# Turning a mixed weight matrix by VectorE blocks and small SBUF transfers instead of TensorE transposes, and reordering the rests of a merged layer

**Profiler page.** How to read it: one execution, slowest core, us unless ns; L and a number is a source line. 1 busy time by engine, 2 the same in 40 slices (tenths; PEclk the granted TensorE clock), 3 DMA queues, 4 the chain that set the end, 5 groups by cost and what they waited for, 6 DMA issues and landing times.

```text
span 497.9 us, 6496 instructions
## 1 busy us (share of the span) xinstructions
PE 491.8 (99%) x2196; PEld 405.6 (81%) x2196; DVE 353.9 (71%) x573; ACT 174.7 (35%) x272; POOL 2.2 (0%) x8
## 2 busy tenths in 40 slices
PE   7999999999999999999999999999999999999997
PEld 6788887888888888888888888888888888888885
DVE  4887998568676878675768678765866764666664
ACT  5646232325342333234443323332434122333330
POOL 0010000000000000000000000000000000000000
PEclk9999999999999999999999999999999999999999
DMA  8833422221313102311323110313222200130001
GB/s 288 351 97 111 136 78 85 91 101 63 128 64 105 43 0 68 122 63 64 126 71 119 42 42 17 110 63 126 63 82 107 81 26 1 63 121 6 0 1 42
DMA packets 9953, 41.94 MB, mean 84 GB/s; under 512 B 1744, under 2 KB 1744, under 8 KB 9936
## 3 DMA queue, kind: packets, MB, share of 16 engines
q1 hardware_dynamic: 8208, 37.79, 21.8%
q10 hardware_dynamic: 1728, 3.93, 2.3%
HBM read 39.62 MB, written 2.10 MB: 84 GB/s over the span
## 4 chain that ended last, share of the span: by engine, by line
PE 95%; DVE 3%; DMA 1%; issue 1%; SPq 0%; DVEq 0%
PE act_ps L211 10%; PE act_ps L213 9%; PE lin_ps L211 9%; PE lin_ps L213 9%; PE act_ps L212 9%; PE lin_ps L212 9%; PE out_ps L213 8%; PE out_ps L211 8%; PE out_ps L212 8%; PE aux_ps L211 1%; PE aux_ps L213 1%; PE aux_ps L212 1%; DMA w_raw<-w_dram 1%; PE aux_ps L372 1%; PE aux_ps L381 1%; PE aux_ps L386 1%
## 5 line engine op out<-in xcount | busy, mean ns | idle before, releaser
L457 ACT ACTIVATE act_out<-act_ps 128x512 f32<-128x512 f32 x96 | 57.4, 598 | 254.7 <-PE act_ps L213 247.3
L513 DVE SCALAR_TENSOR_TENSOR hid_f<-act_out,cur_mix,lin_ps 128x512 f32<-128x512 f32 x64 | 47.9, 748 | 73.2 <-PE lin_ps L213 73.2
L526 DVE TENSOR_TENSOR hid_l<-hid_f,hid_h 128x512 fp32r<-128x512 f32 x112 | 77.6, 693 | 3.9
L432 DVE TENSOR_TENSOR ring_l<-raw,ring_h 128x768 fp32r<-128x768 f32 x80 | 76.1, 951 | 0.1
L426 ACT ACTIVATE ring_h<-raw 128x768 fp32r<-128x768 f32 x80 | 66.8, 838 | 0.0
L524 DVE CAST hid_h<-hid_f 128x512 fp32r<-128x512 f32 x112 | 47.9, 427 | 4.6
L211 PE MATMUL act_ps<-x_h,ring_h 128*128 128x512 f32 x128 | 50.7, 396 | 0.0
L213 PE MATMUL act_ps<-x_l,ring_h 128*128 128x512 f32 x128 | 49.9, 390 | 0.0
L211 PE MATMUL lin_ps<-x_h,ring_h 128*128 128x512 f32 x128 | 49.9, 390 | 0.0
L213 PE MATMUL out_ps<-hid_l,ring_h 128*128 128x512 f32 x128 | 49.8, 389 | 0.0
L212 PE MATMUL act_ps<-x_h,ring_l 128*128 128x512 f32 x128 | 49.8, 389 | 0.0
(11 more groups left out here) (180 smaller groups left out, 805.9 us busy)
## 6 DMA issues: line engine op xcount, KB each, us to landing
raw<-w_dram SPq DMA_DIRECT2D x44, 768.0 KB, 4.4
w_raw<-w_dram SPq DMA_DIRECT2D x4, 512.0 KB, 7.1
out_dram<-out_sb ACTq DMA_DIRECT2D x8, 256.0 KB, 2.0
x_f<-x_dram ACTq DMA_DIRECT2D x3, 512.0 KB, 4.1
x_f<-x_dram SPq DMA_DIRECT2D x2, 256.0 KB, 9.0
const_sb<-consts_dram SPq DMA_DIRECT2D x1, 258.0 KB, 6.8
out_sb<-consts_dram ACTq DMA_DIRECT2D x1, 256.0 KB, 2.8
const_sb<-consts_dram SPq DMA_DIRECT2D x1, 256.0 KB, 7.8
```

What stands on the lines that cost most here:

```text
L432: eng.tensor_tensor(l, src, h.bitcast(F32), ALU.subtract).then_inc(weight_split, 1)
L457: nc.scalar.activation(act_out[:, par, :], act_ps[par][:, :], ACT.Gelu_apprx_tanh).then_inc(act_done, 1)
L513: ins = nc.vector.scalar_tensor_tensor(out=hid_f[:, par, :], in0=act_out[:, par, :], scalar=cur_mix[:, e:e + 1], in1=lin_ps[par][:, :], op ...
L526: nc.vector.tensor_tensor(hid_l[:, buf, :], hid_f[:, par, :], hid_h[:, buf, :].bitcast(F32), ALU.subtract).then_inc(hid_split, 1)
```

**Timings so far.**

| | kernel before |
|---|---|
| time, median of 3 runs | 499.9 us |
| the profiled execution's own time | 499.87 us |
| span of the trace | 497.9 us |
| TensorE matmuls | 491.8 us busy, 99% of the span |
| VectorE | 353.9 us, 71% |
| ScalarE | 174.7 us, 35% |
| chain of waits | TensorE 95%, VectorE 3%, DMA 1%, issue 1% |
| DMA | 41.94 MB, mean 84 GB/s; 1744 packets under 512 B |
| granted TensorE clock | full in all 40 slices |

**Task.**

```python
# x: 4 batches x 512 tokens x 256 features, float32; cond_8: 4 x 8
def _L0_cond_ref(x, y, weight, mask, bias):          # 8 matrices mixed by y, masked
    w_bot = jnp.einsum('bg,got->bot', y, weight * mask[None])
    return jnp.einsum('bnt,bot->bno', x, w_bot) + bias
def _L1_cond_ref(x, w, W_base, b_base, As, Bs):      # base layer plus 8 LoRA pairs of rank 16
    out = jnp.einsum('btc,oc->bto', x, W_base) + b_base
    h = jnp.einsum('btc,erc->bter', x, As)
    return out + jnp.einsum('bter,eor,be->bto', h, Bs, w) * 2.0
# _L2: the expert of argmax(cond_8): silu(x Wu + bu) * (x Wg + bg), then Wd, hidden size 512
# _L3: two of eight experts, weighed, plus a shared one: gelu(x Wg) * (x Wu), then Wd, hidden 1024
x = x + _L0_cond_ref(x, cond_8, ...)
x = x + _L1_cond_ref(x, cond_8, ...)
x = x + _L2_cond_ref(x, cond_8, ...)
x = x + _L3_cond_ref(x, cond_8, ...)
```

**Patch.** The mixture of the later batches is no longer transposed by TensorE and copied back by ScalarE. VectorE turns it in blocks of 32x32 into w0_blocks, and SyncE's queue issues 16 transfers within SBUF, each moving one of the 16 block positions (32 partitions x 4 x 128 bytes) to its place in w0_t. They stand in the queue after the sixth chunk of the pass and ahead of the loads for layer 2. The merged product moves from slot 12 to slot 14, the apply products from 16 to 17, and the rest of the merged weights (low_weff) is made one slot behind the product instead of two. Behind the apply products VectorE first makes both rests straight from PSUM and then writes both full results x_f; TensorE waits for the full results only ahead of layer 2's first down product.

```diff
--- before.py
+++ after.py
@@ -58,13 +58,15 @@
 AT_COPY_X = 0
 AT_LOAD_X = 3
 AT_X0 = 5
-AT_W1, AT_TURN, AT_PROD, AT_APP = 1, 10, 12, 16
+AT_W1, AT_PROD, AT_APP = 1, 14, 17
 W0_STEPS = G + 1
 W0_AT = {1: range(0, 1), 2: range(1, 2), 3: range(2, 3), 4: range(3, 4), 5: range(4, 5), 6: range(5, 6),
          7: range(6, 8), 8: range(8, W0_STEPS)}
 AT_L2_END = STREAM.index(("layer2", U2 - 1)) + LAG + 1
 
 
+BLOCK = 32
+BLOCKS = P // BLOCK
 C_A, C_B, C_AT = 0, D, 2 * D
 LORA = 2 * D
 C_MASK = 0
@@ -115,6 +117,7 @@
         w1_more = sb("w1_more", [P, B - 1, KD * D])
         w1_f = sb("w1_f", [P, KD * D])
         w0_t = sb("w0_t", [P, KD, KD, P])
+        w0_blocks = sb("w0_blocks", [P, KD, D])
         weff_f = w0_sum
         weff_h, weff_l = sb("weff_h", [P, KD, D], F32R), sb("weff_l", [P, KD, D], F32R)
         from_b0 = sb("from_b0", [P, B])
@@ -167,6 +170,7 @@
         b0_lora_done, from_b0_done = sem("b0_lora_done"), sem("from_b0_done")
         a_turned, a_t_stored = sem("a_turned"), sem("a_t_stored")
         w0_turned, w0_t_stored = sem("w0_turned"), sem("w0_t_stored")
+        blocks_turned, blocks_moved = sem("blocks_turned"), sem("blocks_moved")
         bias_summed, front_bias_done = sem("bias_summed"), sem("front_bias_done")
         w0_step, prod_done, app_done = sem("w0_step"), sem("prod_done"), sem("app_done")
         weff_added, weff_high, weff_split = sem("weff_added"), sem("weff_high"), sem("weff_split")
@@ -367,7 +371,10 @@
 
         def merged_products(pe, b, m, ps, w1):
 
-            pe.wait_ge(w0_t_stored, KD * b + m + 1)
+            if isinstance(b, int) and b == 0:
+                pe.wait_ge(w0_t_stored, m + 1)
+            elif m == 0:
+                pe.wait_ge(blocks_moved, 16 * BLOCKS * BLOCKS * b)
             for k in range(KD):
                 last = nc.tensor.matmul(ps[:, m * D:(m + 1) * D], w0_t[:, m, k, :],
                                         w1[:, k * D:(k + 1) * D], start=k == 0, stop=k == KD - 1)
@@ -481,10 +488,6 @@
                 nc.scalar.activation(xf_h[:, 1, m, :], aux_ps[m][:, :], ACT.Identity,
                                      bias=front_bias_at(m, b)).then_inc(x_high, 1)
 
-        def store_w0_t(act, b, m, ps):
-            act.wait_ge(w0_turned, KD * b + m + 1)
-            nc.scalar.activation(w0_t[:, m, :, :], ps[:, m * D:(m + 1) * D], ACT.Copy).then_inc(w0_t_stored, 1)
-
         def high_weff(act, b, k):
             act.wait_ge(weff_added, KD * b + k + 1)
             nc.scalar.activation(weff_h[:, k, :], weff_f[:, k, :], ACT.Copy).then_inc(weff_high, 1)
@@ -538,10 +541,12 @@
 
             for m in range(KD):
                 dve.wait_ge(x_high, x_no(b, 1, m) + 1)
+                nc.vector.scalar_tensor_tensor(
+                    out=xf_l[:, 1, m, :], in0=aux_ps[m][:, :], scalar=front_bias_at(m, b),
+                    in1=xf_h[:, 1, m, :].bitcast(F32), op0=ALU.add, op1=ALU.subtract).then_inc(x_split, 1)
+            for m in range(KD):
                 nc.vector.tensor_scalar(x_f[:, m, :], aux_ps[m][:, :], front_bias_at(m, b), None, ALU.add)\
                     .then_inc(x_updated, 1)
-                dve.wait_ge(x_updated, update_no(b, 1, m) + 1)
-                low_part(1, m).then_inc(x_split, 1)
 
         def first_front_low(dve, m):
 
@@ -598,6 +603,12 @@
                     add_group(s, every).then_inc(w0_step, 1)
                 else:
                     apply_mask(every).then_inc(w0_step, 1)
+
+        def turn_blocks(dve, b):
+
+            dve.wait_ge(w0_step, w0_no(b, W0_STEPS))
+            nc.vector.transpose(w0_blocks.rearrange("p m o -> p (m o)"), w0_sum.rearrange("p m o -> p (m o)"))\
+                .then_inc(blocks_turned, 1)
 
         def w0_lead(dve, groups):
 
@@ -708,6 +719,17 @@
                 j = C2 + c
                 load_chunk(0, 0, j, w3[G * C3 + c, :, :], j >= RAW)
 
+            def move_blocks(b):
+
+                sp.wait_ge(blocks_turned, b + 1)
+                for i in range(BLOCKS):
+                    for c in range(BLOCKS):
+                        src = w0_blocks.rearrange("p m (k o) -> p (m k) o", o=P)
+                        dst = w0_t.rearrange("p m k o -> p (m k) o")
+                        sp.dma_start(dst[c * BLOCK:(c + 1) * BLOCK, :, i * BLOCK:(i + 1) * BLOCK],
+                                     src[i * BLOCK:(i + 1) * BLOCK, :, c * BLOCK:(c + 1) * BLOCK])\
+                            .then_inc(blocks_moved, 16)
+
             sp.wait_ge(ids_found, B)
             L2_AFTER = (1, C3 // 2 - 1)
 
@@ -719,6 +741,7 @@
                         load_chunk(LEAD, b, j, w3[bass.ds(e3 * C3 + c, 1), :, :], True)
                         j += 1
                         if (e, c) == L2_AFTER and not last:
+                            move_blocks(b)
                             load_layer2(LEAD, b, j, b + 1)
                             j += C2
 
@@ -779,9 +802,6 @@
                 streamed = [s for s, (kind, _) in enumerate(stream) if kind != "shared"]
                 for s in range(len(stream) + LAG):
                     if stream is STREAM:
-                        if s == AT_TURN:
-                            for m in range(KD):
-                                turn_w0(pe, m, aux_ps[0], w0_no(b + 1, W0_STEPS))
                         if s == AT_PROD:
                             pe.wait_ge(w1_added, b + 1)
                             for m in range(KD):
@@ -819,6 +839,8 @@
                         if d == 0:
                             pe.wait_ge(x3_copied, b + 1)
                             pe.wait_ge(w1_stored, B - 1)
+                        if kind == "layer2" and i == 0:
+                            pe.wait_ge(x_updated, update_no(b + 1, 1, KD))
                         if kind == "layer2":
                             down_products(pe, unit_no(b, d), (U2 + d) % HID, *w, aux_ps, i == 0, i == U2 - 1, l2_half)
                         else:
@@ -919,10 +941,6 @@
                             load_x(b + 1)
                         if s == AT_X0:
                             input_high(act, b + 1)
-                        if s == AT_TURN + 1:
-                            act.wait_ge(w0_turned, KD * (b + 2))
-                            for m in range(KD):
-                                store_w0_t(act, b + 1, m, aux_ps[0])
                         if s == AT_PROD + 1:
                             for k in range(KD):
                                 high_weff(act, b + 1, k)
@@ -1080,10 +1098,12 @@
                             dve.wait_ge(cur_copied, b + 2)
                         if s in W0_AT:
                             w0_steps(dve, b + 1, W0_AT[s])
+                            if s == max(W0_AT):
+                                turn_blocks(dve, b + 1)
                         if s == AT_X0 + 1:
                             for k in range(KD):
                                 input_low(dve, b + 1, k)
-                        if s == AT_PROD + 2:
+                        if s == AT_PROD + 1:
                             for k in range(KD):
                                 low_weff(dve, b + 1, k)
                         if s == AT_APP + 1:
```

**Forecast.** TensorE was taken to bound the kernel, with 95% of the chain of waits on it. Savings of 0.93 + 2 x 0.46 = 1.85 us, additions off the path, gave 498.1 us, 8 times in 10 between 497.6 and 499.5.

**After the run.** The edit hardly moved the run time (-0.37%).

| | before | after |
|---|---|---|
| time, median of 7 runs each | 499.9 us (499.53 to 500.55) | 498.23 us (497.6 to 498.74) |
| ratio after / before | | 0.9963, 95% interval 0.9953 to 0.9973 |
| span of the trace | 497.9 us | 495.5 us |
| TensorE matmuls | 491.8 us, 2196 | 490.9 us, 2184 |
| VectorE, ScalarE | 353.9, 174.7 us | 355.7, 173.1 us |

The kernel is 0.37% faster, 1.7 us. The 12 matmuls that are missing are the transposes, four in each of three passes.

What follows compares the result with a forecast made beforehand.

Steps and rivals of the forecast that it cites:

- the main cause: All three passes: only what leaves TensorE's stream shortens the time, here the group of four transposes in each pass.
- Its sum: TensorE's time saved around the transposes, by distances between starts: 0.93 + 2 x 0.46 = 1.85 us.
- a wait of TensorE for the mask product: First pass, at the transposes: TensorE also waits for the mask product, so 0.93 us goes there against 0.46 in others.
- VectorE's block transpose: VectorE, gapless 72 to 79 us: 0.7 us added; low part for slot 11 ends near 80.0, wanted at 80.3.
- the transfers' chain: SyncE's queue, first pass: sixteen transfers take 5.4 + 3.5 us, landed near 87 us; product in slot 14 near 92.5.
- The landing: End of the small transfers: 3.5 us assumed, taken from the bias load, which landed after 3.5.
- a way to a slower kernel: Slot 14, every pass: transfers over 0.9 us each make TensorE wait, about 507 us; slower by over 0.2%: 0.11.
- the rests of the merged layer: Ahead of layer 2: one slot later but two short passes instead of four, ending about 1 us before they are wanted.

**Why the prediction was right, and which steps missed.**

The prediction said 498.1 us, and 498.23 was measured. That the two lie within 0.13 us is in part luck, as the seven runs spread from 497.6 to 498.74; the lengths of the passes are the closer test. By them the main cause is the one it named: in a kernel in which TensorE has no gap, the transposes of the later batches' mixture were taken out of its stream. With them put back on TensorE and all else of the change kept, the three passes took 120.05, 119.34 and 119.36 us, those of the kernel before (120.04, 119.35, 119.35), against 119.13, 118.85 and 118.85 with the change: the whole 1.91 us. A pass is the time from TensorE's first product for one batch to its first for the next.

- Its sum was 1.85 us: 0.93 in the first pass and 0.46 in each of the two others, read from the distance between the last product ahead of the transposes and the third one behind them. The passes became 0.91, 0.50 and 0.50 us shorter. Reading distances between starts was right; the transposes' busy rows (0.60 to 0.66 us for a group) or the wait row (0.27 us) would each have given another number. The second and third passes gained 0.04 us more than the sum had because it measured only to the third product: the next ones still stood 0.23 to 0.24 us apart where 0.227 is the ordinary step. The first gained 0.02 less than it had.
- It took what the first pass gains beyond the others, 0.47 us by its sum, for a wait of TensorE for the mask product. With the transposes put back on TensorE two slots later, where nothing is waited for, the first pass was 0.41 us shorter than with them in the former slot: the wait, shown as 0.27 to 0.29 us in the rows, costs 0.41. The transposes themselves cost 0.49 to 0.51 us in each pass, 1.5 us of the 1.9.
- It held VectorE's block transpose to be free at an estimated 0.7 us, with 0.3 us to spare in the first pass. The transpose took 0.71 us, and the low part of the next unit's weights, which VectorE makes behind it, was ready 0.3 us before its use. With the block transposes and the transfers left out altogether (the later batches then take the first batch's mixture) the passes stayed the same to 0.01 us.
- The step that missed is the size of the transfers' chain. It took the bias load's issue, 0.34 us, for one of the sixteen and came to 8.9 us from the first issue to the last landing, which left 5.5 us ahead of the merged product in the first pass. An issue took 0.60 us and came every 0.68, so the chain took 12.1 us and 3 us were left (5.3 in the second pass). The outcome did not turn on it, but the margin in the first pass was little more than half of what was stated. The landing was overestimated, 3.5 us against 1.8.
- It named a way to a slower kernel: if each transfer costs over 0.9 us, TensorE waits for them ahead of the merged product. They came every 0.68 us, so it wasn't taken, but the mechanism is real: with the product two slots earlier TensorE waited 4.85, 2.86 and 2.81 us for the transfers, and the kernel took 513.3 us beside 499.71. The price put on that way, 507 us at 3 us a pass, was the wait alone. Behind the longest wait TensorE's granted clock was 0.50, the product took 3.8 us instead of 1.9, and the passes grew by 17.8 us for 10.5 us of waits.
- It said that the rests of the merged layer, which VectorE now makes ahead of the full results, would be ready about 1 us before layer 2 wants them. They were, at 120.06 against 121.11 in the first pass. What it did not price is that this order is a condition of the gain: with the former order kept, the passes were 0.77, 0.78 and 0.78 us longer, 2.3 us in all, and the kernel took 499.87 us beside 499.57. Later slots and new order together bring nothing, as the kernel with the transposes put back shows; the order makes up for the later slot of the apply products, which was moved with the later product, and that for the transfers. Whether the apply products could have stayed in their former slot, with the former order, wasn't tried.

The Trainium skill, page "VectorE: DVE Perf Modes", section "Rules for kernel authors", advises TensorE for a 128x128 transpose where the result may lie in PSUM. Here leaving TensorE gained 1.9 us, since TensorE was the engine without a gap, and the other engines had the time.

**What to carry to other kernels.**

Where one matmul starts every 0.23 us without a gap, price what leaves or enters TensorE's stream by the distance between starts, not by busy time, and expect a wait to cost more than the profile shows (here 0.41 us for 0.27 to 0.29, and 0.77 for 0.48). A way around the bottleneck engine that goes over many small transfers is paid in the queue's issue time: count the issues, take their time from a transfer of the same shape, and move the consumer behind the last landing. When that pushes later steps back, look for the next deadline (here the rests ahead of layer 2), because missing it by half a microsecond in each pass cost more here than the whole gain.

**What the runs showed of the hardware.**

- The issue of a transfer of 32 partitions x 4 x 128 bytes took 0.60 us on SyncE's queue (0.585 to 0.752), that of the 5 KB bias load 0.34 us. The sixteen issues are 10.8 of the 12.1 us to the last landing in the first pass, so the time of such a chain is the time of its issues. Whether an issue's length follows the bytes, the rows or the number of pieces wasn't tried. The Trainium skill, page "DMA: Bandwidth & Descriptors", section "Issuing engines are not separate DMA queues", calls the time to initiate a DMA "usually small relative to the DMA itself"; for these small transfers one issue is a third of its 1.8 us to landing, and in a row of sixteen it is nearly all.
- VectorE's block transpose of 128x512 f32 took 0.71 us, about what its two- and three-operand passes of that size take (0.68 to 0.75); the cast of that size took 0.43.
- With the merged product two slots earlier, the granted clock of TensorE was 0.50 from 89 to 92 us, behind a wait of 4.85 us that ended at 87.9, and 0.97 in the 4 us after that. Behind waits of 2.86 and 2.81 us it was 0.80 over 8 us and 0.68 over 10 us, and the eight matmuls of the product took 3.54 and 3.78 us instead of 1.89. After waits of 0.3 and 0.5 us it stayed at 1.00 in the traces.
